# Expert norm terms applied to gathered fp32 tokens, and a linear product spread over all chunks

**Trace summary.** One profiled execution on the slowest core, in us unless ns is written; L12 is line 12 of the kernel. 1 busy time (PEld: TensorE's weight loads), 2 busy tenths in 40 slices (PEclk: granted clock), 3 DMA queues, 4 the chain that ended last, 5 costly groups with the idle time before them and its releaser, 6 DMA issues.

```text
span 850.7 us, 19729 instructions
## 1 busy us (share of the span) xinstructions
PE 691.0 (81%) x6508; PEld 557.5 (66%) x6509; DVE 530.0 (62%) x1494; ACT 388.4 (46%) x746; POOL 333.8 (39%) x382
## 2 busy tenths in 40 slices
PE   4588999999999994936761189999999999999900
PEld 4365566666888884513761169999999999998800
DVE  6888877777888773789468524444444444444446
ACT  0685555554555552767450044444444444455400
POOL 1000776666777772420003733334343344443110
PEclk9999999999999997875555589999999999999965
DMA  8978544544677685912520011111111111111066
GB/s 279 362 250 268 168 147 156 159 150 141 217 230 247 214 259 184 344 50 74 205 74 0 6 45 39 52 48 45 49 44 49 49 49 49 49 51 39 15 234 243
DMA packets 60829, 113.41 MB, mean 133 GB/s; under 512 B 6835, under 2 KB 39895, under 8 KB 60378
## 3 DMA queue, kind: packets, MB, share of 16 engines
q1 hardware_dynamic: 47542, 76.82, 26.9%
q0 software_dynamic: 13056, 35.67, 13.1%
q10 hardware_dynamic: 164, 0.05, 0.0%
HBM read 87.02 MB, written 25.50 MB: 132 GB/s over the span
## 4 chain that ended last, share of the span: by engine, by line
PE 67%; DVE 14%; DMA 5%; POOL 4%; ACT 4%; issue 3%; SPq 1%; POOLq 0%; DVEq 0%; ACTq 0%
PE ph L1149 18%; PE ph L985 12%; PE pa L1166 9%; PE ph L1166 8%; PE pa L957 6%; PE pb L1015 3%; POOL R L605 2%; PE px L1025 2%; PE pb L1102 2%; DMA A<-expert_rows 2%; PE px L1134 2%; PE pa L924 1%; PE ph L969 1%; PE pa L1096 1%; DVE B L1624 1%
## 5 line engine op out<-in xcount | busy, mean ns | idle before, releaser
L552 POOL DMA_INDIRECT WALL<-message_table,route x160 | 170.5, 1066 | 121.4 <-DMA message_table<-WALL 51.8
L853 ACT ACTIVATE A<-ph,params,small 128x256 f32<-128x256 f32 (+1 forms) x256 | 121.8, 534 | 164.9 <-PE ph L1149 164.9
L1149 PE MATMUL ph<-A,WALL 128*128 128x256 f16 (+1 forms) x1536 | 188.6, 261 | 2.4 <-ACT A L840 1.3
L1829 DVE TENSOR_SCALAR A<-A,small 128x1024 f16<-128x1024 f32 (+1 forms) x64 | 43.3, 687 | 182.5 <-ACT A L853 182.5
L985 PE MATMUL ph<-WALL 128*128 128x160 f16 x1600 | 151.4, 232 | 4.0 <-ACT WALL L714 4.0
L1149 PEld LDWEIGHTS ph<-A,WALL 128*128 x1536 | 139.3, 98 | 20.4 <-issue 3.6
L985 PEld LDWEIGHTS ph<-WALL 128*128 128x128 f16 x1600 | 115.8, 97 | 48.7 <-issue 15.5
L714 ACT ACTIVATE WALL<-pa 128x500 f16<-128x500 f32 x128 | 74.8, 585 | 111.4 <-PE pa L957 111.1
L635 POOL DMA_INDIRECT expert_rows<-R,route x56 | 55.3, 987 | 171.3 <-DVE R L1815 162.2
L1166 PE MATMUL pa<-WALL,A 128*128 x672 | 91.8, 273 | 0.0
L1416 DVE TENSOR_SCALAR R<-WALL 128x500 f16<-128x500 f16 x256 | 91.4, 357 | 0.0
(11 more groups left out here) (320 smaller groups left out, 921.5 us busy)
## 6 DMA issues: line engine op xcount, KB each, us to landing
WALL<-in_L_ffn_W SPq DMA_DIRECT2D x16, 1024.0 KB, 10.9
S<-in_L_ffn_W SPq DMA_DIRECT2D x32, 512.0 KB, 4.0
w_parts<-WALL SPq DMA_DIRECT2D x16, 512.0 KB
WALL<-w_parts SPq DMA_DIRECT2D x2, 4096.0 KB, 15.4
WALL<-in_x SPq DMA_DIRECT2D x8, 768.0 KB, 8.4
A<-expert_rows SPq DMA_DIRECT2D x6, 1024.0 KB, 8.1
message_table<-WALL SPq DMA_DIRECT2D x5, 640.0 KB, 8.7
token_table<-R SPq DMA_DIRECT2D x25, 128.0 KB, 1.7
```

What stands on the lines that cost most here:

```text
L552: pool.indirect_dma_start(out=GS[:, r, :], out_offset=None, in_=t_dram[:, :], in_offset=bass.IndirectOffsetOnAxis(ap=src_g[:, u * ROWS_G + ...
L853: last = act.activation(HF[:, c * SLOT_ROWS + h * w:c * SLOT_ROWS + (h + 1) * w], UP[:, c % 4, h * w:(h + 1) * w], ACT.Gelu, bias=params[: ...
L1149: last = pe.matmul(UP[:, c % 4, h * rows:(h + 1) * rows], w[:, ds(e, 1), k, c * P:(c + 1) * P].rearrange("p a h -> p (a h)"), XT16[i][:, v ...
```

**Timings so far.**

| what | value |
|---|---|
| time, median of 3 runs | 851.7 us (851.26 to 851.93) |
| the profiled execution | 852.5 us, span 850.7 us |
| TensorE busy in matmuls | 691.0 us, 81% of the span |
| VectorE, ScalarE, GpSimd busy | 62%, 46%, 39% |
| bias product L1015, share of the chain | 3% |
| linear product L1025, share of the chain | 2% |
| token transposes L1134, share of the chain | 2% |
| split of the hidden values, second half, L1833, in the stretch 560 to 760 us | 1284 ns for 128x1024 |

**Task.**

```python
x = x + gnn(_layernorm(x), edge_index, ...)          # messages, tanh, gate, x @ lin_W + lin_b, batch norm
x = x + ffn(_layernorm(x)[None], ...)

# inside ffn
logits = xt @ Wr + br
probs = softmax(logits); top_p, top_idx = top_k(probs, 2)
weights = top_p / top_p.sum(-1, keepdims=True)
xn = (xt - mu) * rsqrt(var + 1e-5)
xe = xn[None] * ln_g[:, None, :] + ln_b[:, None, :]
h = gelu(einsum('end,edh->enh', xe, W1) + b1[:, None, :])
y = einsum('enh,ehd->end', h, W2) + b2[:, None, :]
out = (weights[:, :, None] * y_of_the_two_chosen).sum(axis=1)
```

**Patch.** W1 is now scaled by one factor for each expert instead of `ln_g`, and no bias products are made of `ln_b`. The token table holds float32 tokens of the same byte size as the two float16 halves. After the gather TensorE transposes a tile in float32 (4 transposes instead of 8 in float16), ScalarE applies `ln_g` and `ln_b` of the tile's expert while it copies out of PSUM (2 activations, 4 in tiles of two experts, instead of 1), and VectorE makes the two float16 parts between the two halves of the hidden split. In the token steps the split of the token is gone from ScalarE and VectorE, and the buffer V has four places instead of two. The linear product is made one part to each of the 16 chunks. The rest of the diff adapts the scale factors and the records of experts.

```diff
 # ScalarE, side work of the chunks
-                                           scale=gscale[:, ds(e * KD + h, 1)]).then_inc(s_w_hi, 1)
-                    if second and j in (5, 11):
-                        h = (j - 5) // 6
-                        act.wait_ge(s_xl, e * 2 + (h + 1))
+                                           scale=wsc1[:, e:e + 1]).then_inc(s_w_hi, 1)
+                    if j == 9:
+                        act.wait_ge(s_xl, u + 1)
 # TensorE, side work of the chunks
-                    if not second and j in (3, 8):
-                        h = (j - 3) // 5
-                        pe.wait_ge(s_half[h], (e + 1) * 16)
-                        for half in range(2):
-                            r = half * E + e
-                            v = lnbz[:, h, ds(r * (2 * E), 2 * E)]
-                            last = pe.matmul(PB[0:2 * E, :], v, S[:, h * H + half * 512:h * H + (half + 1) * 512],
...
-                        last.then_inc(s_wb, 1)
-                    if second and j in (4, 10):
+                    if j == 5:
+                        if not (isinstance(u, int) and u == 0):
+                            pe.wait_ge(s_xlc, u)
 # token steps: ScalarE, then VectorE
-                    act.activation(XH[s][:, 0:D], V[i], ACT.Copy).then_inc(s_xhi, 1)
...
-                    if since(t, 2):
-                        dve.wait_ge(s_vT, t - 1)
-                        dve.wait_ge(s_xlo, t - 1)
+                    if since(t, 4):
+                        dve.wait_ge(s_vT, t - 3)
+                        dve.wait_ge(s_xh_st[s], (t - s) * 4)
...
-                    dve.tensor_tensor(XH[i][:, D:2 * D], V[i % 2], XH[i][:, 0:D], ALU.subtract).then_inc(s_xlo, 1)
 # expert tiles: ScalarE
-                act.activation(XT16[i].rearrange("p v k t -> p (v k t)"), P16, ACT.Copy).then_inc(s_xt, 1)
+                for h, e in enumerate(es):
+                    for k in range(KD):
+                        last = act.activation(XF[:, k, h * w:(h + 1) * w], PXT[:, k, h * w:(h + 1) * w], ACT.Identity,
+                                              bias=params[:, ds(e * KD + (CB + k), 1)], scale=params[:, ds(e * KD + (CG + k), 1)])
+                last.then_inc(s_xf, 1)
 # expert tiles: TensorE
-                    for q in range(4):
-                        last = pe.transpose(P16[:, q * SLOT_ROWS + h * P:q * SLOT_ROWS + (h + 1) * P],
-                                            XGr[2 * i + h][:, q * P:(q + 1) * P], ident16[:])
+                    for k in range(KD):
+                        last = pe.transpose(PXT[:, k, h * P:(h + 1) * P], XGr[2 * i + h][:, k * P:(k + 1) * P], ident[:])
 # expert tiles: VectorE
+            def token_parts(n, i):
+                dve.wait_ge(s_xf, n + 1)
+                dve.tensor_copy(XT16[i][:, 0, :, :], XF).then_inc(s_xt, 1)
+                dve.wait_ge(s_xt, n * 2 + 1)
+                dve.tensor_tensor(XT16[i][:, 1, :, :], XF, XT16[i][:, 0, :, :], ALU.subtract).then_inc(s_xt, 1)
...
                     split(n, es[i], 0, first)
+                    if not (isinstance(n, int) and n == ST - 1):
+                        token_parts(n + 1, 1 - i)
                     split(n, es[i], 1, first)
```

More of the change, by code:

```diff
@@ L25 @@
 LOW = 64
-XN_SCALE = 1024.0
 EXPONENT = 0x7F800000
@@ L166, in build_gnn_moe @@
         w0 = ring0 + ET + P
-        og0 = w0 + E * (KD + 11) + 4
-        assert og0 + 132 + 2 * E * KD <= 13 * D
+        og0 = w0 + 17 * E + 4
+        assert og0 + 100 + 2 * E * KD <= 13 * D
         OHG = R[:, og0:og0 + ROWS_G * WINDOW // 2].bitcast(F16).rearrange("p (r w) -> p r w", w=WINDOW)
[L170 to L175, removed]
+        wsc1, wsc2 = R[:, w0:w0 + E], R[:, w0 + E:w0 + 2 * E]
+        wm, we, wp, wi, wdiag = (R[:, w0 + E * (2 + 3 * i):w0 + E * (5 + 3 * i)] for i in range(5))
+        wrow = R[0:3 * E, w0 + 17 * E:w0 + 17 * E + 1]
+        bmx = wi[:, 0:E]
         asum = R[:, og0 + 100:og0 + 100 + 2 * E * KD]
-        wmg = R[:, og0 + 132:og0 + 132 + 2 * E * KD]
-        brow = R[0:2 * E, 9 * D:11 * D]
         gcnF = WALL[:, GW0:GW0 + 2 * KD * D].bitcast(F32)
@@ L218, in build_gnn_moe @@
         HN = [RS[:, i, :] for i in range(4)]
-        V = [RS[:, 2, :], RS[:, 3, :]]
+        V = [RS[:, i, :] for i in (6, 7, 2, 3)]
         VT = [RS[:, 4, :], RS[:, 5, :]]
-        XH = [RS[:, i, :].bitcast(F16) for i in (6, 7, 0, 1)]
         WrS = RS[:, 8, 0:KD * E].rearrange("p (k e) -> p k e", k=KD)
@@ L247, in build_gnn_moe @@
         HLO = A[:, 4096:5120].bitcast(F16)
-        XGr = [RS[:, i, :].bitcast(F16) for i in range(4)]
+        XGr = [RS[:, i, :] for i in range(4)]
+        XF = A[:, 5120:5120 + KD * SLOT_ROWS].rearrange("p (k t) -> p k t", k=KD)
         Y = [RS[:, 4 + i, :] for i in range(4)]
@@ L259, in build_gnn_moe @@
         PX = ps("px", [P, 512])
-        P16 = PX[:].bitcast(F16)
+        PXT = PX[:].rearrange("p (k t) -> p k t", k=KD)
         HB = [PA[0], PA[1], Q[0], Q[1]]
@@ L297, in build_gnn_moe @@
         s_xl, s_xlc, s_w2_ld = (sem(n) for n in ("xl", "xlc", "w2_ld"))
-        s_brow, s_b1T, s_lnb, s_w_am, s_w_amT, s_w_amr, s_w_bc, s_w_sc, s_w_hi, s_w_lo = (
-            sem(n) for n in ("brow", "b1T", "lnb", "w_am", "w_amT", "w_amr", "w_bc",
+        s_w_am, s_w_amT, s_w_amr, s_w_bc, s_w_sc, s_w_hi, s_w_lo = (
+            sem(n) for n in ("w_am", "w_amT", "w_amr", "w_bc",
                              "w_sc", "w_hi", "w_lo"))
         s_ring = [sem(f"ring{i}") for i in range(E)]
-        s_abs, s_wb = sem("abs"), sem("wb")
+        s_abs = sem("abs")
         s_summed, s_gate_ld = sem("summed"), sem("gate_ld")
@@ L310, in build_gnn_moe @@
         s_var, s_sq1, s_v2, s_sq2 = (sem(n) for n in ("var", "sq1", "v2", "sq2"))
-        s_v, s_vT, s_vTc, s_log, s_xhi, s_xlo = (sem(n) for n in ("v", "vT", "vTc", "log", "xhi", "xlo"))
+        s_v, s_vT, s_vTc, s_log = (sem(n) for n in ("v", "vT", "vTc", "log"))
         s_xh_st = [sem(f"xh_st{i}") for i in range(4)]
@@ L318, in build_gnn_moe @@
         s_sc = [sem(f"sc{i}") for i in range(4)]
-        s_gcopy, s_xgT, s_xt, s_h1, s_gelu, s_hs, s_y, s_yr = (
-            sem(n) for n in ("gcopy", "xgT", "xt", "h1", "gelu", "hs", "y", "yr"))
+        s_gcopy, s_xgT, s_xf, s_xt, s_h1, s_gelu, s_hs, s_y, s_yr = (
+            sem(n) for n in ("gcopy", "xgT", "xf", "xt", "h1", "gelu", "hs", "y", "yr"))
         s_yload = [sem(f"yload{i}") for i in range(3)]
@@ L342, in since, with experts @@
             return not isinstance(t, int) or t >= n
-        def experts(engine, b):
+        def experts(engine, b, first=-1):
+            r0 = b * RECORD + (first + 1) * 2
             _, v = nc.values_load_multi_w_load_instructions(
-                exp_i[0:1, ds(b * RECORD, 3 * U)], engines={engine}, min_val=0, max_val=E - 1,
+                exp_i[0:1, ds(r0, 3 * U)], engines={engine}, min_val=0, max_val=E - 1,
                 skip_runtime_bounds_check_because="clamped to this range where they are made")
-            mixed = [isinstance(b, int) and b * U + d >= PURE for d in (-1, 0, 1)]
+            mixed = [isinstance(b, int) and b * U + first + d >= PURE for d in range(3)]
             return [[v[2 * d], v[2 * d + 1]] if mixed[d] else [v[2 * d]] for d in range(3)]
@@ L355, in turns @@
             turn(1)
-            with engine.Fori(2, PURE // U) as b:
+            with engine.Fori(2, PURE // U - 1) as b:
                 turn(b)
-            for b in range(PURE // U, NB):
+            for b in range(PURE // U - 1, NB):
                 turn(b)
@@ L488, in store_token @@
             def store_token(t, i):
-                sp.wait_ge(s_xlo, t + 1)
-                sp.dma_start(xn_dram[ds(t * P, P), :], XH[i]).then_inc(s_xh_st[i], 16)
+                sp.wait_ge(s_v, t + 1)
+                sp.dma_start(xn_dram[ds(t * P, P), :], V[i]).then_inc(s_xh_st[i], 16)
             with sp.Fori(0, NT // 4) as g:
@@ L555, in gathers @@
                     ).then_inc(s_slot[i][r // PAIR], 16)
[L556 to L564, removed]
             pool.wait_ge(s_t_st, 16 * NT // 5)
@@ L752, in step @@
                             act.activation(W1hi[:, ds(e, 1), h, :].rearrange("p a h -> p (a h)"), half, ACT.Copy,
-                                           scale=gscale[:, ds(e * KD + h, 1)]).then_inc(s_w_hi, 1)
-                    if second and j in (5, 11):
-                        h = (j - 5) // 6
-                        act.wait_ge(s_xl, e * 2 + (h + 1))
+                                           scale=wsc1[:, e:e + 1]).then_inc(s_w_hi, 1)
+                    if j == 9:
+                        act.wait_ge(s_xl, u + 1)
                         for m in range(KD):
-                            last = act.activation(BT[:, m, ds(e * CH + h * XH2, XH2)], PX[:, m * XH2:(m + 1) * XH2],
+                            last = act.activation(BT[:, m, ds(u * XH2, XH2)], PX[:, m * XH2:(m + 1) * XH2],
                                                   ACT.Identity, bias=params[:, CV + KD + m:CV + KD + m + 1])
@@ L778, in _ @@
```

(117 more changed lines are left out.)

27 lines of the change are left out of this document (7 added, 20 removed).

**After the run.** Run time went down by 1.7%.

The changed kernel takes 836.6 us (median of 4 runs, 835.0 to 837.5) against 851.5 us for the kernel before on the same chip: a ratio of 0.983, 95% interval 0.981 to 0.985, so about 14.5 us faster, with 13 to 16 us inside the interval. The profiled execution took 835.0 us, the fastest of the four, with a span of 833.3 us; the profiled execution before took 852.5 us, above its median, with a span of 850.7 us. So the spans lie further apart than the medians.

A forecast was written before the change was run, and what follows sets the result against it. The prediction took TensorE to pace the chunks, with VectorE and GpSimd close behind. Chunks -24 us, token steps -4 and expert tiles +2 sum to -26 us: 825.5 us, range 817 to 837 us.

The forecast's parts named there:

- the bias products: Chunks: TensorE sets the pace, and removing two products of 1.82 us from each of eight chunks frees 29.1 us.
- how much of it GpSimd keeps: Chunks: VectorE and GpSimd are close behind, 13 to 13.6 us a chunk; about 5 us taken off, leaving -24 us.
- the token steps: Token steps: no engine is full, handing a tile to and fro paces them; taking the split out gives -4 us.
- The wait of 8.9 us for a store of tokens beside the W2 load: Token steps: part of the stretch waits for stores beside the W2 load, and that stays; no separate size.
- what the expert tiles lose: Expert tiles: four float32 transposes on the chain, +2 us; parts ready about 1.5 us before `up` asks.
- The rival named in the prediction: 28 expert tiles each wait 1 us at `up`, and VectorE or GpSimd holds the chunks: about 880 us; slower 0.04.

**Why the prediction was right in direction and too large.**

**The main cause, as forecast: the bias products.** The prediction took the chunk loop to be paced by TensorE and 29.1 us of bias products to be on its path. That held for the kernel before. With those products and their addition to b1 alone taken out of it, the kernel came to 0.984 of its time, where the whole change came to 0.983. The two agree within their intervals, but not by the same sum: the products alone gave 14.7 us in the chunk loop, and the whole change 18.4 us there and a loss of 3.7 us in the expert tiles. And when two of a chunk's ten gathers were left out of the changed kernel, its chunk loop became 29.5 us shorter than before the change.

**What was mis-sized: how much of it GpSimd keeps.** The prediction put ten gathers at 13 to 13.6 us a chunk and TensorE without bias products at 13.3, and took 5 us off the 29.1; sixteen times 0.3 us is that. The loop gave 18.4 us, so 10.7 should have been taken off. Ten gathers take 13.87 us (1.08 us each and gaps of 0.30, where 1.06 and 0.3 were put), and TensorE alone wants 13.08 to 13.18 us in all chunks but one, as the run with two gathers of ten left out shows. So each pace was missed by less than 0.3 us, but the difference between them is 0.7 to 0.8 us and not 0.3. GpSimd is now in front: its gathers follow each other with no wait but their own 0.30 us gaps from 84 to 306 us, and its share of the chain of waits went from 4% to 23%. With two of the ten left out, the loop fell from 230.0 to 218.9 us, and GpSimd waited for TensorE again (46.2 us). The shortest gather takes 0.94 us, and part of the rest is VectorE. With 28 of its 32 weight splits reading one of their two inputs from PSUM instead of SBUF, the same count and length, the mean fell to 1.02 us and the loop became 8.9 us shorter.

**What failed: the token steps.** The step was that no engine is full there and a tile is paced by being handed to and fro, so that taking the split out saves 4 us. The stretch measured 0.5 us less, so 3.5 of the 4 us were missing here. The row it rested on, TensorE busy 15.65 of 25 us, ran from 425 to 450 us and so past the end of the steps at 439 us, into the choice of experts on VectorE. From 416 to 437 us of the kernel before, inside the steps, the profile says (us, then busy time of TensorE, its weight loads, VectorE, ScalarE, GpSimd, and granted clock, DMA share, GB/s):

```profile
416.00:437.00 21.00, 21.00 (x109) 21.00 (x109) 13.87 (x37) 12.95 (x37) 0.00 (x0) 0.50 0.35 118
```

TensorE is full, at a granted clock of 0.50, its lower level of 1.2 GHz. Its step is 0.65 us of router products and 0.52 us of transposes, 1.17 us in both kernels. This is the chain, first before, then after:

```profile
416.46 0.65 PE pb L1102 x4
417.11 0.52 PE pa L1096 x2
417.63 0.65 PE pb L1102 x4
```

```profile
394.13 0.65 PE pb L1070 x4
394.79 0.52 PE pa L1064 x2
395.31 0.65 PE pb L1070 x4
```

Taking work from ScalarE and VectorE frees next to nothing there. The wait of 8.9 us for a store of tokens beside the W2 load is the same in both, as forecast.

**Also off: what the expert tiles lose, and where.** The forecast was +2 us, for float32 transposes on the chain, and that VectorE would have the two float16 parts of the tokens ready before they are needed. Tiles in the steady state cost 10.92 us against 10.93: transposes cost nothing (0.60 and 0.61 us a tile), and VectorE had the time. So the 2 us were put on the wrong cause. The loss of 3.7 us is the start-up, where there is no `down` of an earlier tile to cover the longer chain of activation, copy and subtraction: 14.97 us instead of 11.41 from the first transposes to the first `down` product. The rival named in the prediction, that every tile waits, did not come about; two did, by 1.46 and 1.39 us more than before, and another 0.66 us went to TensorE staying longer on its lower clock level (36 `up` products in 5.31 us at a mean granted clock of 0.80, instead of 4.65 us at 0.92).

The sum was put at -26 us; the stages gave -18.4 (chunks), -0.5 (token steps) and +3.7 (expert tiles), and another -2.2 in the rest, -17.4 us between the two profiled spans. By the timed runs it is -14.5 us, as the profiled run after was the fastest of its four and the one before was above its median. So the direction and the main cause were right, and three terms of the sum were not: 5.6 us too much in the chunks, 3.5 us too much in the token steps and 1.7 us too little for the expert tiles.

**What to carry to other kernels.**

Before pricing the removal of work from the engine in front, work out what each other engine needs for the same loop, gaps between its instructions and its waits for others included. Where two engines are that close, the gain hangs on the small difference of two large numbers: here 0.3 us a chunk was put, 0.7 to 0.8 measured, and 29 us became 18. Read a busy share from a stretch that lies within one stage: a stretch that runs past its end shows idle time that isn't there. A chain that is longer but hidden in the steady state is still paid once at the start of the loop.

**What the runs showed of the hardware.**

A gather issued by GpSimd that starts while VectorE executes a scalar_tensor_tensor with both tensors in SBUF is held up until that ends: 1.96 and 2.00 us against 0.95 us beside an equally long instruction whose second input is a column in PSUM. In the changed kernel 24 gathers of over 1.15 us start inside such an instruction, and each ends 0.81 to 0.83 us after it. With 28 of the 32 instructions changed, the chunk loop was 8.9 us shorter. The change took a column for a whole tensor as well as PSUM for SBUF, and no run parts the two. The Trainium skill says on the page "SBUF — State Buffer", in "Who interferes with whom", that a VectorE instruction with two SBUF inputs contends with a GpSimd instruction that reads SBUF, because its second input comes through a shared interface. A gather takes its row numbers from SBUF; if that makes it such an instruction, moving the input to PSUM frees it by that rule, and the run agrees with it (0.95 us against 1.96 and 2.00).

Four float32 transposes of 128x128 take as long on TensorE at full clock (0.60 us together) as eight of float16 (0.61 us).
